# Attention scores in float32r on two row groups of TensorE, with a new split of the PSUM banks

### Which function is being tuned?

```python
x = inputs.reshape(B, T, NUM_HEADS, HEAD_DIM).transpose(0, 2, 1, 3)
q = x * rotation_params[None, :, None, :]
k = x * entangle_params[None, :, None, :]
v = x
attn_scores = jnp.einsum('bhid,bhjd->bhij', q, k) * scale
attn_weights = jax.nn.softmax(attn_scores, axis=-1)
out = jnp.einsum('bhij,bhjd->bhid', attn_weights, v)
...
x = _layernorm(x + _L0_attn_ref(...))      # self-attention
x = _layernorm(x + _L0_xattn_ref(...))
x = _layernorm(x + _L0_ffn_ref(...))
```

### What was edited?

q and k are now split into two parts only, a float32r one and the rest, and three products of parts stand in 48 rows, with two further rows for the maximum. The same rows are loaded twice, at partitions 0 and 64, and neighbouring blocks of 512 columns take the one copy or the other. The exponents have three PSUM banks in rotation, the sums one. Turning the maxima and turning the output use the two pairs of banks of the maxima in their turn, and the copy of the turned maxima goes from ScalarE to VectorE. The rings of q and k have three places instead of four and the loop holds six heads instead of four.

```diff
-ROWS = 6 * DH
-KROWS = ROWS + 3
-RING = 4
+ROWS = 3 * DH
+KROWS = ROWS + 2
+GROUP = 64
+RING = 3
...
+EX_RING = 3
...
-K_PARTS = [(0, 3, 0), (48, 2, 0), (80, 1, 0)]
-Q_PARTS = [(0, 1, 0), (16, 1, 0), (32, 1, 0), (48, 1, 1), (64, 1, 1), (80, 1, 2)]
+K_PARTS = [(0, 0), (16, 1), (32, 0)]
+Q_PARTS = [(0, 0), (16, 0), (32, 1)]
...
-    k_ring = [sb(o, [P, L], BF16) for o in o_ring]
-    q_ring = [sb(o + 4 * KB, [P, L], BF16) for o in o_ring]
+    k_ring = [sb(o, [P, L], F32R) for o in (O_KQ, O_KQ + 16 * KB, O_RING)]
+    q_ring = [sb(o, [P, L], F32R) for o in (O_KQ + 8 * KB, O_Y, O_RING + 8 * KB)]
...
+    def ex_bank(e):
+        return ps[:, 4 + e % EX_RING, :]
+    o_ps = ps[:, 7, :]
+    out_t = [t[:, 0, 0:NT * 17].rearrange("p (s c d) -> p s c d", s=4, d=17) for t in mx_ps]
+    mt_ps = [t[:, 0, 0:P] for t in mx_ps]
...
             for n in range(2):
-                k0 = half * 1024 + n * CHUNK
-                last = pe.matmul(mx_ps[half][:, n, :], q_ring[b][0:ROWS, tile * P:(tile + 1) * P],
-                                 k_ring[b][0:ROWS, k0:k0 + CHUNK], start=True, stop=True)
+                k0, r = half * 1024 + n * CHUNK, slice(n * GROUP, n * GROUP + ROWS)
+                last = pe.matmul(mx_ps[slot][:, n, :], q_ring[b][r, tile * P:(tile + 1) * P],
+                                 k_ring[b][r, k0:k0 + CHUNK], start=True, stop=True)
...
+            pe.wait_ge(S("probs_ready"), e + 1)
+            r = slice(c % 2 * GROUP, c % 2 * GROUP + KROWS)
+            pe.matmul(ex_bank(4 * n + c), k_ring[b][r, j * P:(j + 1) * P],
+                      q_ring[b][r, c * CHUNK:(c + 1) * CHUNK], start=True, stop=True).then_inc(S("scores_ready"), 1)
...
                 values(it, n)
-                if more and not wide:
-                    scores(it, n + 1, 2)
+                if more(n + 1):
                     scores(it, n + 1, 3)
...
+                if j == 0 and n:
+                    turn_out(h - 1, (hb + 1) % 2, at + use, use % 2)
+                if j == 12 and more(n + UNITS):
+                    turn_maxima(h + 1, at + use, use % 2)
...
+                    maxima(mb, 0, g % UNITS, at + use, use % 2)
...
+                    maxima(mb, 1, g % UNITS, at + use, use % 2)
...
+                if more(n + 2):
+                    for c in range(EX_RING):
+                        scores(it, n + 2, c)
```

More of the change, by code:

```diff
@@ L26 @@
 F32 = mybir.dt.float32
+F32R = mybir.dt.float32r
 BF16 = mybir.dt.bfloat16
@@ L37 @@
 CT = D // P
-ROWS = 6 * DH
-KROWS = ROWS + 3
-RING = 4
-LOOPS = 3
+ROWS = 3 * DH
+KROWS = ROWS + 2
+GROUP = 64
+RING = 3
+BODY = 6
+LOOPS = 2
 UNITS = 16
-AHEAD = 20
+AHEAD = 21
+EX_RING = 3
+FILL_USES = 2 * AHEAD + 1
+BODY_USES = BODY * (2 * UNITS + 2)
 CHUNK = 512
@@ L112, in decoder_layer @@
     xT = sb(O_Y, [P, CT, L])
-    parts = [sb(O_SP + 8 * KB * n, [P, CT, L], BF16) for n in range(6)]
-    full = [sb(O_FR + 8 * KB * n, [P, L]) for n in range(2)]
+    O_FULL, O_HIGH = (O_SP, O_FR), (O_SP + 16 * KB, O_P)
+    full = [[sb(O_FULL[c] + 8 * KB * n, [P, L]) for n in range(2)] for c in range(CT)]
+    high_r = [[sb(O_HIGH[c] + 8 * KB * n, [P, L], F32R) for n in range(2)] for c in range(CT)]
+    high = [[t[:, :].bitcast(F32) for t in ts] for ts in high_r]
     ctxT = sb(O_T1, [P, CT, LC])
@@ L150, in decoder_layer @@
     wrec_b = mid([P, 1])
-    small = Region(O_S, O_S + 5 * KB + 700)
+    small = Region(O_S, O_RING)
     select, identb = small([P, P + 68]), small([P, P], BF16)
@@ L190, in decoder_layer @@
     mx_ps = [ps[:, 0:2, :], ps[:, 2:4, :]]
[L192 to L204, removed]
+    def ex_bank(e):
[3 more added lines that the diff above has]
+    mt_ps = [t[:, 0, 0:P] for t in mx_ps]
+    ks = nc.dram_tensor("k_parts", [2, D, L], F32, kind="Internal").ap()
+    qs = nc.dram_tensor("q_parts", [2, D, L], F32, kind="Internal").ap()
     sems = {}
@@ L237, in load, with mT_uses, rows @@
     def load(sp, b, h):
[L239 to L247, removed]
+        for r in (0, GROUP):
+            for o, m in K_PARTS:
+                sp.dma_start(k_ring[b][r + o:r + o + DH, :].bitcast(F32), ks[m, bass.ds(h * DH, DH), :])\
+                  .then_inc(kq_loaded[b], 16)
+            for o, m in Q_PARTS:
+                sp.dma_start(q_ring[b][r + o:r + o + DH, :].bitcast(F32), qs[m, bass.ds(h * DH, DH), :])\
+                  .then_inc(kq_loaded[b], 16)
+    def mT_uses(it, hb, left=None):
+        before = hb * UNITS + 11
+        if left is not None:
+            before = min(before, left - AHEAD - 1)
+        return FILL_USES + 2 + it * BODY_USES + 2 * before + 2 * hb + 1
+    def rows(sp, b, uses):
+        sp.wait_ge(S("mx_free"), uses + 2)
+        for r in (0, GROUP):
+            sp.dma_start(q_ring[b][r + ROWS:r + KROWS, :].bitcast(F32).rearrange("p (t i) -> p t i", i=P), mT[:, :])\
+              .then_inc(m_rows[b], 16)
     @block.sync
@@ L257, in _, with send_first @@
         x_v = A["x"].rearrange("(n p) c -> p n c", p=P)
[L259 to L272, removed]
+        def send_first(ring, parts, m, tile):
+            for r in (0, GROUP):
+                for o, part in parts:
+                    if part == m:
+                        sp.dma_start(ring[0][r + o:r + o + DH, :].bitcast(F32), tile[0:DH, :]).then_inc(S("first_loaded"), 16)
+        sp.wait_ge(S("high_ready"), 3)
+        send_first(q_ring, Q_PARTS, 0, high[0][0])
+        sp.wait_ge(S("high_ready"), 4)
+        sp.wait_ge(S("k_ones_first"), 1)
+        send_first(k_ring, K_PARTS, 0, high[0][1])
+        sp.wait_ge(S("low_ready"), 3)
+        send_first(q_ring, Q_PARTS, 1, full[0][0])
+        sp.wait_ge(S("low_ready"), 4)
+        send_first(k_ring, K_PARTS, 1, full[0][1])
         def send_parts(c):
-            for n in range(6):
-                dst = ks if n >= 3 else qs
-                sp.dma_start(dst[n % 3, c * P:(c + 1) * P, :], parts[n][:, c, :]).then_inc(parts_out[c], 16)
+            for m, tiles in enumerate((high[c], full[c])):
+                sp.dma_start(qs[m, c * P:(c + 1) * P, :], tiles[0][:, :]).then_inc(parts_out[c], 16)
+                sp.dma_start(ks[m, c * P:(c + 1) * P, :], tiles[1][:, :]).then_inc(parts_out[c], 16)
         send_parts(0)
@@ L311, in _ @@
         with sp.Fori(0, LOOPS) as it:
-            for hb in range(RING):
+            for hb in range(BODY):
                 step(it, hb, True, True)
-        for hb in range(H - LOOPS * RING):
-            h = LOOPS * RING + hb
-            step(LOOPS, hb, h + 1 < H, h + RING < H)
+        for hb in range(H - LOOPS * BODY):
+            h = LOOPS * BODY + hb
+            step(LOOPS, hb, h + 1 < H, h + RING < H, (H - LOOPS * BODY) * UNITS)
         o_v = out.rearrange("(n p) c -> p n c", p=P)
@@ L370, in context, with maxima, turn_maxima, scores @@
                 last.then_inc(S("kv_ps"), 1)
-        def maxima(b, half, tile, use):
+        def maxima(b, half, tile, use, slot):
             pe.wait_ge(S("mx_free"), use + 1)
             for n in range(2):
-                k0 = half * 1024 + n * CHUNK
-                last = pe.matmul(mx_ps[half][:, n, :], q_ring[b][0:ROWS, tile * P:(tile + 1) * P],
-                                 k_ring[b][0:ROWS, k0:k0 + CHUNK], start=True, stop=True)
+                k0, r = half * 1024 + n * CHUNK, slice(n * GROUP, n * GROUP + ROWS)
+                last = pe.matmul(mx_ps[slot][:, n, :], q_ring[b][r, tile * P:(tile + 1) * P],
+                                 k_ring[b][r, k0:k0 + CHUNK], start=True, stop=True)
             last.then_inc(S("mx_ready"), 1)
-        def turn_maxima(h, bank):
+        def turn_maxima(h, use, slot):
             pe.wait_ge(S("split_ready"), h + 1)
[L383 to L395, removed]
+            pe.wait_ge(S("mx_free"), use + 1)
+            pe.transpose(mt_ps[slot], msplit[:, :, :].rearrange("p m t -> p (m t)"), ident[:, :])\
+              .then_inc(S("mx_ready"), 1)
+        def scores(it, n, c):
+            hb, j = n // UNITS, n % UNITS
+            e = it * (BODY * UNITS * 4) + 4 * n + c
+            b = hb % RING
+            if j == 0 and c == 0:
+                pe.wait_ge(m_rows[b], (it * (BODY // RING) + hb // RING) * 32 + 32)
+            pe.wait_ge(S("probs_ready"), e + 1)
+            r = slice(c % 2 * GROUP, c % 2 * GROUP + KROWS)
+            pe.matmul(ex_bank(4 * n + c), k_ring[b][r, j * P:(j + 1) * P],
+                      q_ring[b][r, c * CHUNK:(c + 1) * CHUNK], start=True, stop=True).then_inc(S("scores_ready"), 1)
         def values(it, n):
@@ L400, in values, with turn_out @@
             if j == 0:
-                pe.wait_ge(S("mT_copied"), it * RING + hb + 1)
-            pe.wait_ge(S("probs_ready"), (it * (RING * UNITS) + n) * 4 + 6)
+                pe.wait_ge(S("o_copied"), it * BODY + hb + 1)
+                pe.wait_ge(S("v_ready"), it * BODY + hb + 1)
+            pe.wait_ge(S("probs_ready"), (it * (BODY * UNITS) + n) * 4 + 4 + EX_RING)
             for c in range(4):
```

(197 more changed lines are left out.)

146 lines of the change are left out of this document (61 added, 85 removed).

### What did one profiled run look like?

One profiled execution on the slowest core, in us unless ns is written; L12 is line 12 of the kernel. 1 busy time (PEld: TensorE's weight loads), 2 busy tenths in 40 slices (PEclk: granted clock), 3 DMA queues, 4 the chain that ended last, 5 costly groups with the idle time before them and its releaser, 6 DMA issues.

```text
span 974.1 us, 15202 instructions
## 1 busy us (share of the span) xinstructions
PE 879.9 (90%) x4695; PEld 317.6 (33%) x4695; DVE 763.5 (78%) x1010; ACT 643.4 (66%) x1192; POOL 206.8 (21%) x169
## 2 busy tenths in 40 slices
PE   4999999999989999999899999999999999978122
PEld 2552232323323323232223232333333222765011
DVE  6896888888858888888688888888878850787987
ACT  4345777777757777777577777777777779503065
POOL 4279040744070610000000000000000000510455
PEclk9797999999979999999899999999999999998655
DMA  8743010101010101010101010101000000000002
GB/s 291 233 163 132 1 34 2 34 2 33 2 35 1 34 1 34 2 33 2 35 1 34 2 34 2 33 3 33 2 1 1 1 1 1 1 1 0 0 1 86
DMA packets 15204, 32.62 MB, mean 33 GB/s; under 512 B 3974, under 2 KB 9622, under 8 KB 14742
## 3 DMA queue, kind: packets, MB, share of 16 engines
q1 hardware_dynamic: 14838, 31.50, 10.6%
q10 hardware_dynamic: 288, 0.11, 0.0%
HBM read 22.22 MB, written 8.39 MB: 31 GB/s over the span
## 4 chain that ended last, share of the span: by engine, by line
PE 82%; DVE 11%; ACT 3%; issue 2%; POOL 2%; DMA 0%; DVEq 0%; ACTq 0%; POOLq 0%
PE ps L394 27%; PE ps L404 26%; PE ps L377 23%; PE ps L367 2%; DVE t L1150 2%; DVE t L1278 2%; POOL t L766 2%; PE ps L412 1%; DVE t L1013 1%; DVE t L1083 1%; ACT t L660 1%; PE ps L485 1%; DVE t L1384 1%; ACT t L612 0%; DVE t L1363 0%
## 5 line engine op out<-in xcount | busy, mean ns | idle before, releaser
L1013 DVE TENSOR_REDUCE t<-ps 128x1 f32<-128x1024 f32 x512 | 603.8, 1219 | 144.8 <-PE ps L377 144.4
L660 ACT ACTIVATE t<-ps 128x512 f32<-128x512 f32 x1024 | 552.8, 595 | 193.2 <-PE ps L394 193.0
L394 PE MATMUL ps<-t,t 99*128 99x512 bf16 x1024 | 321.1, 389 | 8.2 <-issue 5.8
L377 PE MATMUL ps<-t,t 96*128 96x512 bf16 x1024 | 273.8, 386 | 5.7 <-DVE t L1013 2.8
L404 PE MATMUL ps<-t,t 128*32 128x512 f32 x2048 | 276.2, 612 | 0.6 <-ACT t L660 0.6
L766 POOL TENSOR_TENSOR t<-t,t 128x256 f32<-128x256 f32 (+7 forms) x57 | 84.0, 1484 | 669.7 <-DVE t L1039 639.6
L394 PEld LDWEIGHTS ps<-t,t 99*128 99x128 bf16 x1024 | 81.0, 98 | 343.0 <-ACT t L660 299.8
L377 PEld LDWEIGHTS ps<-t,t 96*128 96x128 bf16 x1024 | 98.2, 98 | 130.2 <-DVE t L1013 13.9
L766 POOL TENSOR_TENSOR t<-t 128x512 f32<-128x512 f32 (+4 forms) x52 | 86.0, 1656 | 51.2 <-DVE t L1150 44.2
L404 PEld LDWEIGHTS ps<-t,t 128*32 128x32 f32 x2048 | 40.5, 108 | 65.1 <-issue 63.2
L584 PE MATMUL ps<-t,t 128*128 128x128 bf16 x32 | 4.1, 310 | 41.6 <-ACT t L743 41.6
(11 more groups left out here) (188 smaller groups left out, 401.6 us busy)
## 6 DMA issues: line engine op xcount, KB each, us to landing
t<-q_parts SPq DMA_DIRECT2D x90, 64.0 KB
q_parts<-t SPq DMA_DIRECT2D x6, 512.0 KB, 4.1
k_parts<-t SPq DMA_DIRECT2D x6, 512.0 KB, 5.1
t<-k_parts SPq DMA_DIRECT2D x15, 192.0 KB
t<-x SPq DMA_DIRECT2D x4, 512.0 KB, 7.4
t<-k_parts SPq DMA_DIRECT2D x15, 128.0 KB
layer_out<-t SPq DMA_DIRECT2D x7, 256.0 KB, 2.2
t<-tab_fwd SPq DMA_DIRECT2D x1, 1728.0 KB, 7.0
```

The lines of the kernel that those rows point to most:

```text
L377: last = pe.matmul(mx_ps[half][:, n, :], q_ring[b][0:ROWS, tile * P:(tile + 1) * P], k_ring[b][0:ROWS, k0:k0 + CHUNK], start=True, stop=True)
L394: pe.matmul(ex_bank(c, wide), k_ring[b][0:KROWS, j * P:(j + 1) * P], q_ring[b][0:KROWS, c * CHUNK:(c + 1) * CHUNK], start=True, stop=True) ...
L660: act.activation(probs[4 * (n % 2) + r][:, :], ex_bank(r, wide), ACT.Exp).then_inc(S("probs_ready"), 1)
L1013: dve.tensor_reduce(mx[:, g // UNITS % 2, g % UNITS, half:half + 1], mx_ps[half], AX.XY, ALU.max).then_inc(S("mx_free"), 1)
```

### How fast was the old version?

| what | value |
|---|---|
| profiled execution, own time | 975.41 us |
| its span | 974.1 us |
| TensorE (PE) busy | 879.9 us, 90% |
| VectorE (DVE) busy | 763.5 us, 78% |
| ScalarE (ACT) busy | 643.4 us, 66% |
| GpSimd (POOL) busy | 206.8 us, 21% |
| chain that ended last | PE 82%, DVE 11%, ACT 3% |
| lines of that chain | L394 27%, L404 26%, L377 23% |

### What was expected?

TensorE was taken to bound the loop at 2.88 us a unit, then VectorE at 2.35 us; with 0.215 us added, 2.57 us. So 0.31 x 236 = 73 us off 976 gave 903 us, range 875 to 975.

### Faster or slower?

Run time went up by 0.98%.

The changed kernel takes 984.32 us (median of 4 runs, 981.47 to 987.24), the one before 975.69 us: a ratio of 1.0098, with a 95% interval from 1.0055 to 1.0141. It is about 1% slower; 903 us was forecast. The profiled execution took 981.47 us, its span is 979.9 us.

The account below looks back on a forecast made before the run.

Parts of the forecast that it names:

- I forecast 2.57 us: Attention unit: VectorE's 2.35 us plus one block of 0.215 us, 0.31 us less than before, for 236 of 256 units.
- The two assumptions on TensorE under it: Attention loop: float32r block streams at bfloat16's 0.215 us, and two row groups run at once; TensorE needs about 2.07 us.
- TensorE's own chain of 2.88 us: Attention unit before: scores 0.49, values 0.99, scores 0.54, maxima 0.86 on TensorE, taken as the bound.
- VectorE, with 2.35 us and a block on top for handoffs: Attention unit after: VectorE becomes the bound with 2.35 us for two reductions; 0.215 us added as an estimate.
- The last 20 units, counted as nothing: End of attention loop: these units have no maxima, so no gain or loss was counted for them.
- the one block of 0.215 us that I added to each unit: Attention unit: estimate for handoffs and small VectorE operations at head changes, including the copy moved from ScalarE.
- The start, counted as nothing: Kernel start: two parts made instead of three but twice the rows loaded; nothing counted.
- The other side: Whole kernel: strongest way to a slower result was float32r at float32-pass rate, about 1130 us; slower by over 2% 0.21.
- blocks at the rate of a float32 pass: Attention loop rival: float32r block takes 0.50 us, unit 3.49 us, kernel about 1130 us; slower by over 2% 0.21.
- row groups that don't overlap: Attention loop rival: bfloat16 rate without overlap, TensorE about 2.7 to 2.9 us a unit, time near 960; within 2% 0.13.

### Why was the prediction wrong?

The prediction was 903 us, the measured time 984.32 us against 975.69 before. The main cause: the change does make a unit of the attention loop shorter, 2.61 instead of 2.88 us, which is worth 67 us over 240 units, but all of it is given back outside the ordinary unit: some 26 us at head changes, 25.7 us in the last units, 13.8 us at the start, some 3 us at the loop's edge and 2 us more in units at the lower clock.

- **The unit, right in size.** I forecast 2.57 us and it is 2.61. The two assumptions on TensorE under it held: with all blocks put into one row group, at a clock of 0.50, a float32r block took 0.43 us, which is the 0.215 us of a bfloat16 block at the full clock, and eight blocks took 3.71 us instead of 2.20 at that clock, so the row groups overlap. The Trainium skill says of small products in different row groups that they run at once ("TensorE: Matmul & The Clock Gate", "Part 3: Packing small matmuls — row/col tiling"); this trace agrees, with those 2.20 us against 3.71.
- **What bounds it, wrong before and after; that the size fits is luck.** I took TensorE's own chain of 2.88 us as the bound before, so that work taken off TensorE would shorten the unit. But the units of the kernel before that have no maxima take 2.89 and 2.88 us too: a cycle of TensorE and ScalarE, with two exponents of together 1.09 us and the values of 0.99 us in it, held the unit there through the two banks of the exponents. For the changed kernel I named VectorE, with 2.35 us and a block on top for handoffs. VectorE still idles 0.25 us a unit. What the traces of the changed kernel show is a cycle of 2.60 us with one exponent in it: the fourth block of scores, its exponent 0.59, the third block of the next unit, the values 0.99. It stays at 2.60 us where there are no maxima at all, and with four unread blocks put in their place it is 2.61. With the cycle opened there, by two more banks and the fourth block ahead of the values, the unit without maxima fell to 1.96 us. So less work on TensorE could not shorten the unit by itself, and the third bank of the exponents is a part of the gain. How much of it is argued and not shown: no run gives the old blocks a third bank, or opens the cycle in the middle of the loop. By an estimate from the rows the old blocks need 8 x 0.215 + 0.99 = 2.71 us of TensorE, so that the bank alone could not give the whole 0.28 us.
- **The last 20 units, counted as nothing: the first step of the sum that failed.** The last head had 1.96 us a unit before (29.4 us for 15), since all four blocks stood ahead of the values and two freed banks took part. The new order drops that, so they run at the cycle's 2.60 us; then the clock falls to 0.50 and they take 4.07, 55.1 us for the same 15. Four unread blocks a unit on TensorE kept the clock at 1.00 and the units at 2.61 us, and the kernel took 961.5 us; with their exponents in five banks instead of three and the fourth block ahead of the values a unit took 1.96 us and the kernel 952.5 us, 2.4% less than before (ratio 0.9756, 0.9701 to 0.9811). Of the 30.4 us between the profiled executions of that kernel and the changed one 27.1 lie in the last 20 units; 4.2 lie where the clock came back earlier behind the loop's edge, which this edit doesn't touch. So it is the last units, nearly alone, that turn the result from 1% slower to faster than before.
- **Head changes, put into the one block of 0.215 us that I added to each unit: mis-sized.** The change leaves one bank for the sums and lets the turning of the output take a pair of the maxima's banks. Per head that costs 2.67 us above the ordinary unit, against 0.85 before. With the turning also left out of the kernel that has five banks in its last units, the first unit of a head fell from 4.28 to 2.61 us, and the time from 952.5 to 926.9 us. Moving the turning behind the scores brought only 0.2 us a head: it then stood behind a reduction of 1.23 us that held the same banks. The other 1.00 us of a head, at its last unit and where the maxima are turned, was not taken apart.
- **The start, counted as nothing.** I set fewer parts against twice the rows. The rows won: the first maxima begin 8.1 us later, behind 12 copies in a row on one queue, and the first values 13.8 us later; 4.1 us of the difference lie where the maxima alternate with products for the next part. This is read from the traces; no run isolates it.
- **The other side.** The two rivals that I named, blocks at the rate of a float32 pass and row groups that don't overlap, are both out. It ended on the slower side by ways that I had not named.

What stays open is why the loop's edge takes 15.9 us once where two edges took 13.1 together. The traces show where it goes: the chain holds 1.91 and 6.32 us in which an engine waited for nothing that the profile shows, against 2.83 and 3.02 us at the two edges before, and behind it four units run at the clock of 0.50 or come out of it (4.14 to 3.77 us).

### What carries over to other kernels?

Split the forecast of a loop change into start, steady unit, change of head, edge of the loop and end, and price each from rows: here the unit was right to 0.04 us and the sum wrong by 81 us. When one engine gets less work in a loop, look for the cycle through two engines that a small buffer ring closes, and look for a stretch where the freed work is absent as the test of it: here the trace of the kernel before had one, and its units were no shorter there. A bank taken from one purpose for another is paid where the purposes meet, at the change of head, and a stretch in which TensorE waits in every unit can cost its clock as well, as it did here.

### What did the runs show of the hardware?

- TensorE's clock stood at 0.50 of full speed, that is 1.2 of 2.4 GHz, while the profile shows the engine busy without a gap. With all float32r blocks in one row group (48 and 50 rows) it fell between 20 and 40 us, where TensorE was busy 8.75 of 20 us, and did not come back up to the end of the attention loop. In the changed kernel, with two groups, it fell in the same 20 us (8.29 of 20 us busy, mean clock 0.52) and was back at a mean of 0.97 in the next 20. With one group the trace shows from 800 to 900 us:

```profile
800.00:900.00 100.00, 100.00 (x291) 47.51 (x284) 41.56 (x41) 38.00 (x71) 1.06 (x2) 0.50 0.12 17
```

  With the same blocks in two groups TensorE was busy 99.08 of 100 us and the clock was at 1.00. The Trainium skill says that the gate goes by how busy the engine has been ("TensorE: Matmul & The Clock Gate", "What's actually happening"); the busy share of the profile alone does not tell it here, and the measurement decides.
- In the last units, at a busy share of 32.66 of 35 us, the clock was at 0.50; ahead of its fall, from 778.10 to 788.60 us, the engine was busy 9.47 of 10.50 us. With four unread blocks more in each unit it was busy 30.00 of 30 us and the clock stayed at 1.00, and the kernel with more work was the shorter one (ratio to before 0.9842 against 1.0098).
- A 512-column block of float32r streamed as fast as one of bfloat16: four in one row group took 1.71 us at the clock of 0.50, in both types.
- The weights of a float32r block of 128 columns took 184 ns to load in the loop, those of a bfloat16 block 98 ns. Two blocks of maxima that stand alone between other work took 0.43 us in both kernels, although in the new one they lie in two row groups; the load of 0.18 us begins there with the blocks. The Trainium skill says that a fast weight load is for types other than FP32 ("TensorE: Matmul & The Clock Gate", "Weight-path perf modes — Fast Weight Load (FWL) and DoubleRow"); the two numbers fit that, and no run here tries it by itself.
